# The two row-maxima products of a slot as 64-row products side by side

## The diff under test

A second copy of the rounded queries, `QD`, is stacked on partitions 64 to 127. Both maxima products of a slot are issued together ahead of the slot's first scores block: the first with the queries on rows 0 to 63 (`QS`) and the first copy of the keys, the second with rows 64 to 127 (`QD`) and the second copy. The low parts of the queries are no longer in the maxima. Each head gets two more transfers, and the counts that are waited for follow. The pieces of the prologue still run as single 128-row products.

```diff
-STACKED = 128
+STACKED = 160
+FIRST_STACKED = 128
+LATE_STACKED = 96
+LOW_STACKED = 64
...
-    for (e, p), place in zip(pieces(w), (first, second)):
-        place.append(("max", p, e))
+    first += [("max", p, e) for e, p in pieces(w)]
...
+        QD = sb("QD", [P, 2, S], F16)
...
                     sp.dma_start(QS[HD + at:HD + at + HD // 2, slot, :], SG[of:of + HD // 2, 1, :]).then_inc(stacked[slot], 16)
+                    sp.dma_start(QD[HD + at:HD + at + HD // 2, slot, :], SG[of:of + HD // 2, 0, :]).then_inc(stacked[slot], 16)
...
+            def max_pair(p, n, slot):
+
+                last, ends = [], [k + w == (t + 1) * P for t, k, w in PIECES[p:p + 2]]
+                for half, queries in enumerate((QS[0:HD, slot, :], QD[HD:P, slot, :])):
+                    t, k, w = PIECES[p + half]
+                    last.append(pe.matmul(WK[:, bank_of(n + half), 0:w], queries[:, t * P:(t + 1) * P],
+                                          KK[half * HD:half * HD + HD, slot, k:k + w],
+                                          start=True, stop=not ends[half]))
+                for half in range(2):
+                    if ends[half]:
+                        w = PIECES[p + half][2]
+                        last[half] = pe.matmul(WK[:, bank_of(n + half), w - P:w], IDB[:, :], MK[:, 0, :],
+                                               start=False, stop=True)
+                if ends[0] and not ends[1]:
+                    last[0].then_inc(max_ready, 2)
+                else:
+                    last[0].then_inc(max_ready, 1)
+                    last[1].then_inc(max_ready, 1)
...
-                        max_piece(a, n, e % 2)
+                        if a % 2:
+                            max_pair(a - 1, n - 1, e % 2)
...
-                                pe.wait_ge(stacked_low[g // UNITS % 2], i * (STACKED // 2) + (STACKED // 2) * (g // SLOTS + 1))
+                                pe.wait_ge(stacked_low[g // UNITS % 2], LOW_STACKED * (i + g // SLOTS + 1))
```

More of the change, by code:

```diff
@@ L395, in _ @@
             first_keys(1, second_half)
+            for at, of in STACKS[0]:
+                sp.dma_start(QD[HD + at:HD + at + HD // 2, 0, :], SG[of:of + HD // 2, 0, :]).then_inc(second_half, 16)
             sp.wait_ge(low_ready, 2 * NCH)
@@ L773, in _ @@
                     if a == 0:
-                        pe.wait_ge(first_stack, 128)
+                        pe.wait_ge(first_stack, FIRST_STACKED)
                     if PIECES[a][0] == 8 and PIECES[a][1] == 0:
-                        pe.wait_ge(second_half, 64)
+                        pe.wait_ge(second_half, LATE_STACKED)
                     max_piece(a, n + FIRST, 0)
@@ L787, in _ @@
                         pe.sem_inc(unit_summed, PBUF)
-                        pe.wait_ge(stacked_low[0], STACKED // 2)
+                        pe.wait_ge(stacked_low[0], LOW_STACKED)
                         pe.wait_ge(kl_ready, 1)
@@ L1293, in pair @@
                         if k == 0:
-                            act.wait_ge(second_half, 64)
-                            act.wait_ge(first_stack, 128)
+                            act.wait_ge(second_half, LATE_STACKED)
+                            act.wait_ge(first_stack, FIRST_STACKED)
                             for slot in range(2):
@@ L1298, in pair @@
                                     act.wait_ge(stacked[slot], STACKED * (i + pairs - 1 + slot))
-                                act.wait_ge(stacked_low[slot], i * (STACKED // 2) + STACKED // 2 * pairs)
+                                act.wait_ge(stacked_low[slot], LOW_STACKED * (i + pairs))
                         high(k, i * ROPES + (pairs * ROPES + k))
```

## The program it belongs to

```python
xn = _layernorm(x)
q = (xn @ wq.T), k = (xn @ w_kv_down.T) @ w_k_up.T      # 16 heads of 64, latent of 64
v = (xn @ w_kv_down.T) @ w_v_up.T
q = q * cos + _rotate_half(q) * sin ; k = k * cos + _rotate_half(k) * sin
scores = jnp.einsum('bhsd,bhtd->bhst', q, k) / jnp.sqrt(jnp.float32(D))
scores = scores + causal
probs = softmax(scores)
out = jnp.einsum('bhst,bhtd->bhsd', probs, v)
x = x + out @ wo.T + _L0_ffn_ref(xn, ...)
# then _layernorm, and x + _L1_attn_ref + _L1_ffn_ref (a coupling network, three cycles)
```

## The kernel as it stood

| What | Before |
|---|---|
| median of 3 runs | 868.29 us |
| the profiled execution's own time | 866.12 us |
| its span | 864.3 us |
| PE busy | 789.9 us (91%) |
| POOL busy | 664.5 us (77%) |
| DVE busy | 661.4 us (77%) |
| ACT busy | 486.9 us (56%) |
| chain that ended last, by engine | PE 75%, DVE 17%, ACT 3% |
| of it, line 557 (maxima products) | 12% |

### Its profile

One profiled execution on the slowest core, in us unless ns is written; L12 is line 12 of the kernel. 1 busy time (PEld: TensorE's weight loads), 2 busy tenths in 40 slices (PEclk: granted clock), 3 DMA queues, 4 the chain that ended last, 5 costly groups with the idle time before them and its releaser, 6 DMA issues.

```text
span 864.3 us, 24750 instructions
## 1 busy us (share of the span) xinstructions
PE 789.9 (91%) x10220; PEld 525.3 (61%) x10220; DVE 661.4 (77%) x1352; ACT 486.9 (56%) x849; POOL 664.5 (77%) x716
## 2 busy tenths in 40 slices
PE   2746899999999999999999999999999999999768
PEld 1324466766676667666676667666766666677325
DVE  6874688778877887788868886888788877775575
ACT  7630366656665656556655665565656655666543
POOL 1853599979998899889987998799979997888100
PEclk9866799999999999999999999999999999999989
DMA  9340003030213012301211030303030303000223
GB/s 264 90 103 1 1 2 75 2 75 2 52 26 75 2 27 51 70 7 27 51 38 38 2 75 6 72 2 75 2 76 2 75 2 74 2 3 2 51 49 98
DMA packets 19713, 37.71 MB, mean 44 GB/s; under 512 B 5521, under 2 KB 10769, under 8 KB 19601
## 3 DMA queue, kind: packets, MB, share of 16 engines
q1 hardware_dynamic: 19600, 36.13, 17.6%
HBM read 6.69 MB, written 1.05 MB: 9 GB/s over the span
## 4 chain that ended last, share of the span: by engine, by line
PE 75%; DVE 17%; ACT 3%; issue 2%; POOL 1%; DMA 0%; DVEq 0%; ACTq 0%
PE WK L557 12%; PE ST L585 11%; PE ST L584 11%; DVE MP L1005 7%; PE OO L604 7%; PE OO L606 6%; PE OO L602 6%; DVE WK L1047 2%; DVE XN L1050 2%; PE WK L544 2%; PE WK L614 2%; PE WK L546 2%; PE WK L545 2%; PE WK L569 1%; PE ST L588 1%
## 5 line engine op out<-in xcount | busy, mean ns | idle before, releaser
L1427 POOL TENSOR_TENSOR PL<-PR 128x512 f16<-128x512 f32 (+3 forms) x640 | 564.7, 913 | 106.3 <-ACT PR L1270 104.5
L1270 ACT ACTIVATE PR<-ST,SC 128x512 f32<-128x512 f32 (+3 forms) x640 | 376.5, 621 | 243.0 <-PE ST L585 137.9
L1005 DVE TENSOR_REDUCE MP<-WK 128x1 f32<-128x512 f32 (+3 forms) x640 | 372.8, 606 | 107.2 <-PE WK L557 87.5
L602 PE MATMUL OO<-LS,PR 128*128 128x65 f16 x2176 | 230.9, 192 | 0.9 <-POOL PL L1427 0.7
L604 PE MATMUL OO<-LS,PR 128*128 128x64 f16 x2176 | 230.4, 193 | 0.0
L606 PE MATMUL OO<-LS,PL 128*128 128x65 f16 x2176 | 229.9, 192 | 0.0
L557 PE MATMUL WK<-KK,QS 128*128 128x512 f16 (+3 forms) x640 | 225.4, 354 | 4.8 <-DVE XN L1050 2.3
L585 PE MATMUL ST<-QM,KL 65*128 65x512 f16 (+3 forms) x640 | 224.0, 350 | 0.0
L584 PE MATMUL ST<-QS,KK 128*128 128x512 f16 (+3 forms) x640 | 222.8, 348 | 0.0
L602 PEld LDWEIGHTS OO<-LS,PR 128*128 128x128 bf16 x2176 | 201.8, 97 | 28.6 <-POOL PL L1427 1.4
L604 PEld LDWEIGHTS OO<-LS,PR 128*128 128x128 bf16 x2176 | 200.2, 97 | 23.2 <-issue 0.2
(11 more groups left out here) (233 smaller groups left out, 820.7 us busy)
## 6 DMA issues: line engine op xcount, KB each, us to landing
QS<-SG SPq DMA_DIRECT2D x64, 128.0 KB, 2.3
KK<-SG SPq DMA_DIRECT2D x60, 128.0 KB, 2.3
QM<-SG SPq DMA_DIRECT2D x32, 128.0 KB, 2.4
KL<-SG SPq DMA_DIRECT2D x32, 128.0 KB, 2.4
SG<-COS SPq DMA_DIRECT2D x16, 128.0 KB, 2.3
X<-x SPq DMA_DIRECT2D x4, 256.0 KB, 4.0
COS<-cosT SPq DMA_DIRECT2D x2, 512.0 KB, 10.5
SIN<-sinT SPq DMA_DIRECT2D x2, 512.0 KB, 13.6
```

What stands on the lines that cost most here:

```text
L602: pe.matmul(o, PH[:, b, j, ts], LS[:, k0 + j, 0:L + 1], start=(k0 + j + t == 0), stop=False, skip_group_check=True)
L1005: v.tensor_reduce(MP[:, t, k // CH:k // CH + 1], WK[:, bank_of(n), 0:w], AX.X, ALU.max)\
L1270: act.activation(PR[:, g % PBUF, j, n0:CH], ST[:, scores_bank(g - LAG, j), n0:CH], ACT.Exp, scale=SC[:, 0:1]).then_inc(probs_ready, 1)
L1427: pool.tensor_tensor(PL[:, b, j, n0:CH], PR[:, b, j, n0:CH], PH[:, b, j, n0:CH], ALU.subtract)\
```

## Timing with the edit

Run time went up by 4.1%.

The kernel took 903.51 us (median of 4 runs, 899.69 to 904.95) against 867.57 us for the kernel before, run beside it: a ratio of 1.041 with a 95% interval of 1.0369 to 1.045, or 36 us more.

The account below looks back on a forecast made before the run. TensorE was taken to set the pace: overlap saves 51 us over sixteen heads, less 2 us for the prologue, 49 us; a third goes to GpSimd and bank waits, leaving about 32 us. Forecast 836 us, range 820 to 858.

Parts of the forecast that it names:

- Overlap is full: In the loop's maxima pairs, the two 64-row products on different row halves run together, as layer 4's 32-row products did.
- A pair costs its longer member: On TensorE, shorter members of a head's 20 pairs cost nothing: 3.2 us a head, 49 us off in all.
- Bank waits inside a third of the gain: Before a slot's first scores, waits for two free banks, together with GpSimd, take a third of 49 us.
- GpSimd would take the rest: Where rotated keys' low parts fall on GpSimd, it becomes the limit; it and bank waits take a third of 49 us.
- The other side: In the slots, halves run one after the other, saving no columns; slot about 0.01 us longer, 871 us; chance 0.08.

## Looking back

### Why the prediction was wrong

The changed kernel is 36 us slower (903.51 against 867.57 us), where 32 us faster was forecast. The main cause is two costs of issuing the products as a pair of halves. TensorE loses about 0.1 us at each change between 64-row and 128-row products, 63 us over 307 pairs, which the forecast put at nothing; and a pair wants two of the three shared banks at once, 24 us, of which it allowed too little.

- **Overlap is full: right.** The forecast took it from four 32-row products at the kernel's end that ran at the same time. In the changed kernel the two halves start 0.01 us apart, a pair of two 512s gives way to the next product after 0.32 us where 1,024 columns in a row take 0.43, and with each pair issued twice the second pair starts 0.22 us after the first: twice the columns in the time of one product. The saving of 48 us of TensorE's columns is real.
- **"A pair costs its longer member": the step that failed.** A pair costs its longer member and about 0.20 us more: 0.098 us between the last 128-row product and the pair, 0.106 us between the pair and the next 128-row product, where the kernel before has 0.002 us at both places. The weight loads show the same border: the next product's load is normally issued while the product before streams, but at a change of form it is issued only with its own product, about 0.1 us after the old form's last column. A load is 0.09 to 0.10 us long; whether the gap is such a load that nothing hides or the array emptying, these records do not tell. Over 307 pairs this is 63 us, more than the 48 us saved. The kernel before with single 64-row products, which gain nothing, took 973.24 us, 106.5 us more for 614 products; with every pair made twice, and no further change of form, only 53.6 us were added, less than the 64 us of added columns. The rows that the forecast leaned on had four products of one form side by side, and so could show the overlap but not the price of coming in and going out. The Trainium skill has the rule, in TensorEngine Tiling (Array Packing), Key Properties: "Mode switching requires drain". The runs agree with it, in that the gap comes at each change and not inside the 64-row form; the page gives no time for it, and by these runs it is 0.10 us each way.
- **Bank waits inside a third of the gain: mis-sized.** The forecast saw that both pieces now need a free bank before the slot's first scores, and left them and GpSimd a third of 49 us, 17 us, together. With full 128-row products in the new placement the kernel took 890.65 us: 24 us for the placement alone. 22 us in 600 are 24 waits of 0.56 to 1.28 us in slots where a transpose of maxima takes the third bank while VectorE still works on a rotation. With the pair moved behind the first scores block in those slots, and nothing else changed, it took 875.36 us against 868.28 us, 7 us.
- **GpSimd would take the rest: wrong.** With the shorter products left out and no 64-row form, TensorE is busy for 93.10% and GpSimd for 87.52%, and the kernel took 864.82 us. GpSimd is full in some stretches (10.00 of 10 us in 420 to 430), as the forecast had read it, but none of TensorE's waits listed between 150 and 750 us is for it: 16.0 us are pairs that wait for a bank with a rotation in it, and 10.6 us transposes that wait for a chunk's maxima, both on VectorE. So the forecast's 32 us could not have been had in this placement even with a free change of form.
- **The other side was named with the wrong price.** The way to a slower kernel was given as halves that run one after the other, 871 us, with 0.01 us a slot for the bank wait. The halves overlap, and the kernel is slower all the same.

The sum closes within a few us: 24 us for the placement; and for the halves 63 us of changes of form less 48 us of columns, 15 us, where the difference of the two kernels was 12 us in one placement (ratios 1.041 and 1.0271) and 14 us with the pairs of the transposes' slots moved behind the first scores block (889.41 against 875.36 us). The 63 us are a little high: 24 of some 250 pairs between 150 and 750 us stand behind a wait for a bank that is as long with 128-row products (up to 1.28 us in both), so their way in costs nothing more, about 3 us by an estimate from these numbers. What is left of the placement's cost once those pairs are moved, 7 us, was not isolated. Waits ahead of the pairs come to 11 us in 600 of that trace against 3 us in the kernel before, which is about its size; but the two extra transfers of each head are in it too, and no run had them alone.

### What to carry to other kernels

Two 64-row products on different halves of the array's rows overlapped in full here, but ask how often a kernel goes into that form and out of it: both ways together cost 0.20 us, almost what a pair of 512-column products saves (0.22 us). On these numbers a single pair with a member of 384 columns or fewer loses, and the form would pay where several pairs follow each other; no run here had such a gain. And count the buffers that a joint issue needs at the same moment: two products that must start together wait for the later of two banks, and the whole in-order queue behind them waits too. Rows that show an overlap among products of one kind say nothing about the border to the other kind.

### What the hardware showed

- At a change between 64-row and 128-row products the next weight load was issued only with its own product, and that product came late: by 0.098 us on the way in (median of 201 pairs behind value products, all within 0.096 to 0.101 us) and by 0.106 us on the way out (42 pairs). A 65-row product after a 128-row one had no such gap (0.22 us to its start, as any other).
- Inside the 64-row form loads are hidden and the two halves keep full rate: two pairs of 512 columns started 0.22 us apart.
- Taking 47 us of products out of TensorE gave 26 us of time, although TensorE was the busiest engine at 95.61%: in a loop with three shared banks the rest became idle time of TensorE, and the waits listed there are for VectorE.
